# Expert stages entered half by half: normalisation, routing, scatters and shared expert split into two token halves

**Profile.** How to read it: one execution, slowest core, us unless ns; L and a number is a source line. 1 busy time by engine, 2 the same in 40 slices (tenths; PEclk the granted TensorE clock), 3 DMA queues, 4 the chain that set the end, 5 groups by cost and what they waited for, 6 DMA issues and landing times. The chain is left out here.

```text
span 1367.8 us, 23382 instructions
## 1 busy us (share of the span) xinstructions
PE 1226.2 (90%) x7476; PEld 1064.7 (78%) x7476; DVE 831.2 (61%) x2025; ACT 817.4 (60%) x1782; POOL 778.6 (57%) x657
## 2 busy tenths in 40 slices
PE   6899999999977699995999999999999986859994
PEld 4688888888856476763899999999999985647772
DVE  5767777777767232336777777777776766523332
ACT  4777777777734133342877877777778764213331
POOL 4156766666524535662576777667777641635663
PEclk9999999999979799997999999999999999969997
DMA  2255756664329536653222222122222015825666
GB/s 100 55 153 144 178 127 160 145 159 94 74 68 266 166 52 140 109 87 104 59 60 58 72 64 69 54 55 61 64 74 65 20 43 154 259 86 85 108 111 134
DMA packets 95815, 141.42 MB, mean 103 GB/s; under 512 B 8505, under 2 KB 79161, under 8 KB 93881
## 3 DMA queue, kind: packets, MB, share of 16 engines
q1 hardware_dynamic: 76896, 99.49, 28.1%
q0 software_dynamic: 16608, 21.37, 9.4%
q10 hardware_dynamic: 2232, 19.56, 4.8%
HBM read 99.72 MB, written 40.68 MB: 103 GB/s over the span
## 5 line engine op out<-in xcount | busy, mean ns | idle before, releaser
L1208 POOL DMA_INDIRECT sums_d<-e_y,xg x94 | 146.0, 1554 | 139.1 <-ACT e_y L1146 126.4
L406 POOL TENSOR_TENSOR ms_a<-m_a,ms_a 128x384 fp32r<-128x384 f32 x128 | 130.2, 1017 | 99.7 <-ACT ms_a L402 99.6
L1299 DVE COPY e_hT<-ps 88x256 f32<-88x256 f32 x94 | 39.6, 421 | 152.4 <-PE ps L1077 118.0
L1064 PE MATMUL ps<-w,e_xT 128*128 (+1 forms) x376 | 128.4, 464 | 0.8 <-ACT e_xT L1132 0.6
L833 DVE TENSOR_TENSOR m_a<-ps,e_a 128x384 f32<-128x384 f32 x128 | 71.1, 555 | 70.1 <-PE ps L272 67.5
L270 PE MATMUL ps<-xn_hi,aw_hi 128*128 128x512 f32 x256 | 107.8, 421 | 1.9 <-DVE bmat_lo L765 1.9
L406 POOL TENSOR_TENSOR ms_b_lo<-m_b,ms_b_hi 128x384 fp32r<-128x384 f32 x64 | 64.8, 1013 | 77.6 <-ACT ms_b_hi L402 77.6
L272 PE MATMUL ps<-xn_hi,aw_lo 128*128 128x512 f32 x256 | 101.5, 396 | 0.0
L271 PE MATMUL ps<-xn_lo,aw_hi 128*128 128x512 f32 x256 | 101.3, 396 | 0.0
L406 POOL TENSOR_TENSOR qk_lo<-qf,qk_hi 128x512 fp32r<-128x512 f32 x64 | 84.2, 1337 | 24.5 <-ACT qk_hi L402 24.5
L1087 PE MATMUL ps<-w,e_hT 88*128 (+1 forms) x376 | 97.3, 382 | 0.0
(11 more groups left out here) (311 smaller groups left out, 4507.7 us busy)
## 6 DMA issues: line engine op xcount, KB each, us to landing
rows_a<-a_rows_d SPq DMA_DIRECT2D x64, 256.0 KB, 4.9
xg<-slots_d SPq DMA_DIRECT2D x94, 138.0 KB
w<-moe_up ACTq DMA_DIRECT2D x8, 1408.0 KB
slots_d<-slot_init SPq DMA_DIRECT2D x10, 1104.0 KB, 8.5
wconv_raw<-b_conv SPq DMA_DIRECT2D x16, 513.0 KB, 3.6
aw_raw<-a_heads SPq DMA_DIRECT2D x32, 256.0 KB, 2.9
wvo_raw<-b_vo SPq DMA_DIRECT2D x16, 512.0 KB, 3.6
rows_b<-b_rows_d SPq DMA_DIRECT2D x32, 256.0 KB, 4.9
```

The source lines that it names most:

```text
L406: return nc.gpsimd.tensor_tensor(dst[1], src, f32(dst[0]), ALU.subtract).then_inc(sem(done_sem), 1)
L1064: ins = nc.tensor.matmul(ps[:, 2 + t % 2, 0:2 * E_HIDDEN], e_xT[:, t % 2, k], weights_of(w13, t, at_w, k * 2 * E_HIDDEN, 2 * E_HIDDEN), st ...
L1208: nc.gpsimd.indirect_dma_start(sums_d[f][t % CHAINS], bass.IndirectOffsetOnAxis(ap=xg[:, t % XG, ROW_ID:ROW_ID + 1].bitcast(U32), axis=0), ...
L1299: nc.vector.tensor_copy(e_hT[0:HALF_E, t % 2], ps[0:HALF_E, 4 + t % 2, 0:2 * P].rearrange("p (j m) -> p j m", j=2)).then_inc(sem("e_hT"), 1)
```

**Old kernel.**

| what | before |
|---|---|
| time, median of 3 runs | 1368.99 us (1368.58 to 1371.93) |
| the profiled execution | 1370.1 us, span 1367.8 us |
| TensorE busy | 1226.2 us, 90% of the span |
| VectorE busy | 831.2 us, 61% |
| ScalarE busy | 817.4 us, 60% |
| GpSimd busy | 778.6 us, 57% |
| scatters of rows to the slot tables | 64.7 us in the 64 of one line's group, mean 1.011 us |
| adds to the tables of sums | 146.0 us in 94 |

**Computes.**

```python
x = x + attn_a(layernorm(x))     # x: 4 x 256 tokens x 256; 32-head state-space layer
x = x + ffn(layernorm(x))        # expert stage 0
x = x + attn_b(layernorm(x))     # 16-head gated linear attention with a causal convolution
x = x + ffn(layernorm(x))        # expert stage 1, the same weights
def ffn(x):                      # 1024 tokens, 16 experts of width 176, shared expert of width 704
    shared = silu_and_mul(x @ shared_gate_up_w.T) @ shared_down_w.T
    shared = shared * sigmoid(x @ sgate_w.T)
    topk_w, topk_ids = top_k(softmax(x @ gate_w.T), 4)
    for e in range(16):          # a sum over the four chosen experts of each token
        coef = sum(where(topk_ids == e, topk_w, 0))
        acc += (silu_and_mul(x @ w13[e].T) @ w2[e].T) * coef
    return shared + acc
```

**Patch.** The first half of the tokens is normalised inside the last phase of the first layer, and inside the last head of the second. For this the last head makes half of its values itself. The square root moves from ScalarE to VectorE as an integer guess and three Newton steps. Choosing, ranking and slots run once for each half; the scatters of a half wait for the slots of that half only. The shared expert's steps are ordered by half. The experts' weights are requested by the SP queue after the shared expert's tiles 2 and 3, instead of by ScalarE's queue. The shared result and x are stored in one table of sums, so the end adds two tables instead of adding each to x. The loads for the second layer, five together behind tile 20, go out one or two at a time behind tiles 16, 20, 24 and 28.

```diff
+        def norm_guess_dve(step, c):
+
+            v, r, t = (norm_cols(a, c) for a in (ln_v, ln_r, ln_t))
+            step(nc.vector.tensor_scalar(v, norm_cols(ln_mv, c)[:, :, 1], EPS, None, ALU.add))
+            step(nc.vector.tensor_scalar(t.bitcast(I32), v.bitcast(I32), 1, None, ALU.arith_shift_right))
+            step(nc.vector.tensor_scalar(r.bitcast(I32), t.bitcast(I32), -1.0, float(ROOT_GUESS), ALU.mult, ALU.add))
+
+        def norm_root_dve(step, c, steps):
+
+            v, r, t = (norm_cols(a, c) for a in (ln_v, ln_r, ln_t))
+            for _ in range(steps):
+                step(nc.vector.tensor_tensor(t, r, r, ALU.mult))
+                step(nc.vector.scalar_tensor_tensor(t, t, -0.5, v, ALU.mult, ALU.mult))
+                step(nc.vector.scalar_tensor_tensor(r, t, 1.5, r, ALU.add, ALU.mult))
...
+        def a_norm_dve(dve, step, n):
+
+            if n == 7:
+                dve.wait_ge(sem("x_updated1"), 2 * (PHASES - CHUNKS) + 1)
+                norm_stats_dve(step, range(0, 2))
+            if n == 9:
+                x_final(dve, 1, 0)
+                norm_stats_dve(step, range(2, 4))
+            if n == 10:
+                norm_mean_dve(step, blocks_of(0))
+                norm_guess_dve(step, 0)
+            if n == 11:
+                norm_root_dve(step, 0, ROOT_STEPS)
+            if n in (12, 13):
+                norm_scale_dve(range(2 * n - 24, 2 * n - 22))
...
+        SEQUENCE = [(0, 0), (1, 0), (0, 1), (1, 1)] + [(i, c) for i in range(2, S_TILES) for c in range(CHUNKS)]
...
+        def f_second_pe(pe, f):
+
+            if f == 0:
+                f_up_pe(pe, f, 1)
+                f_down_pe(pe, f, 0)
+                norm_pe(pe, 1, 1)
+                f_ranks_pe(pe, f, 0)
+                f_logits_pe(pe, 1, f, 1)
+            else:
+                norm_pe(pe, 3, 1)
+                f_up_pe(pe, f, 1)
+                f_logits_pe(pe, 3, f, 1)
+                f_ranks_pe(pe, f, 0)
+                f_down_pe(pe, f, 0)
+
+        def f_pe(pe, f):
+
+            f_second_pe(pe, f)
+            f_up_part_pe(pe, f, 2, 0)
+            f_turn_pe(pe, f, 1)
+            f_up_part_pe(pe, f, 2, 1)
+            f_down_pe(pe, f, 1)
+            f_up_part_pe(pe, f, 3, 0)
+            f_ranks_pe(pe, f, 1)
+            f_up_part_pe(pe, f, 3, 1)
+            for j in range(4, HIDDENS):
+                f_up_pe(pe, f, j)
+                f_down_pe(pe, f, j - 2)
+            for j in range(HIDDENS - 2, HIDDENS):
+                f_down_pe(pe, f, j)
             f_experts_pe(pe, f)
...
         def f_pool(pool, n, f):
...
             pool.wait_ge(sem("slots_ready"), 16 * len(INITS))
-            routed(pool, "dve", f, "slots")
             for b in range(BLOCKS):
+                if b % CHUNK_BLOCKS == 0:
+                    routed(pool, "dve", f, f"slots{b // CHUNK_BLOCKS}")
                 for k in range(TOP_K):
                     nc.gpsimd.indirect_dma_start(slots_d[f], bass.IndirectOffsetOnAxis(ap=slot4_i[:, b, k:k + 1], axis=0),
                                                  rows[:, b, :], None).then_inc(sem("slots_stored"), 16)
...
         def f_dve(dve, n, f):
             step = stepper(dve)
...
+            f_zero_dve(step)
+            f_weights_dve(dve, f, 0, step)
+            f_slots_dve(dve, f, 0, step)
+            if f == 1:
+                f_h_dve(dve, f, 1)
+            f_choose_dve(dve, f, 1, step)
+            f_h_dve(dve, f, 2)
+            f_mask_dve(dve, f, 1, step)
+            f_weights_dve(dve, f, 1, step)
+            f_slots_dve(dve, f, 1, step)
...
         def f_last_dve(dve, n, f, c):
             dve.wait_ge(sem(f"sums_loaded{c}"), 16 * CHAINS * (f + 1))
...
+            for b in range(2 * c, 2 * c + 2):
+                half = slice(HALF * b, HALF * (b + 1))
+                nc.vector.tensor_tensor(of_batch_x(b), sums[:, 0, half], sums[:, 1, half], ALU.add
+                                        ).then_inc(sem(f"x_updated{n + 1}"), 1)
...
+        def f_sp(sp, n, f):
+            for i in range(2):
+                gu_split(sp, f, i)
+                d_split(sp, f, i)
+                f_tile_sp(sp, i + 2)
+            sp.wait_ge(sem("ln_norm"), BLOCKS * (n + 1))
+            for g in range(W_GROUPS):
+                span = slice(g * GROUP_E * E_STRIDE, (g + 1) * GROUP_E * E_STRIDE)
+                sp.dma_start(w13[:, span], moe_up[:, span]).then_inc(sem(f"w_loaded{g}"), 16)
+                sp.dma_start(w2[0:HALF_E, span], moe_down[:, span]).then_inc(sem(f"w_loaded{g}"), 16)
+            for i in range(2, S_TILES - 2):
+                gu_split(sp, f, i)
+                d_split(sp, f, i)
+                f_tile_sp(sp, i + 2)
             sp.wait_ge(sem("slots_stored"), 16 * BLOCKS * TOP_K * (f + 1))
             for t in range(TILES):
+                if t == X_STORE:
+                    sp.wait_ge(sem("f_shared"), BLOCKS * (f + 1))
+                    sp.dma_start(sums_d[f][X_CHAIN][0:TOKENS, :].rearrange("(b p) m -> p b m", p=P), x[:]
+                                 ).then_inc(sem("x_stored"), 16)
...
+                if f == 0 and t in B_EARLY:
+                    b_first_sp(sp, B_EARLY.index(t))
...
+        def b_last_dve(dve, h, p, step):
+
+            for b in range(2):
+                b_exponents_dve(dve, h, b)
+            b_score_dve(dve, h, 0)
+            b_values_dve(dve, h, p, 2)
+            b_score_dve(dve, h, 1)
+            b_values_dve(dve, h, p, 3)
+            for b in range(2, BATCH):
+                b_exponents_dve(dve, h, b)
+            for b in range(2):
+                b_value_dve(dve, h, b)
+                b_score_dve(dve, h, 2 + b)
+            norm_dve(dve, 3, 0)
+            b_value_dve(dve, h, 2)
+            b_value_dve(dve, h, 3)
+            x_final(dve, 3, 1)
+            norm_stats_dve(step, blocks_of(1))
+            norm_lo_dve(dve, 3, 0)
+            norm_mean_dve(step, blocks_of(1))
+            norm_guess_dve(step, 1)
+            norm_root_dve(step, 1, ROOT_STEPS)
+            norm_scale_dve(blocks_of(1))
+            f_choose_dve(dve, 1, 0, step)
+            f_h_dve(dve, 1, 0)
+            f_mask_dve(dve, 1, 0, step)
+            norm_lo_dve(dve, 3, 1)
```

More of the change, by code:

```diff
@@ L219, in build_layer @@
[L219 to L226, removed]
@@ L236, in build_layer @@
[L236 to L243, removed]
@@ new lines, in build_layer @@
+        beyond = at_byte("beyond", Z + 71392, [P, CHUNK_BLOCKS, EXPERTS])
+        slot_top = at_byte("slot_top", Z + 71648, [P, BLOCKS, 8])
+        slot4_i = at_byte("slot4_i", Z + 71904, [P, BLOCKS, TOP_K], U32)
+        over = at_byte("over", Z + 72032, [P, EXPERTS, 7])
+        more = at_byte("more", Z + 72480, [P, EXPERTS])
+        more_slot = at_byte("more_slot", Z + 72544, [P, EXPERTS])
+        more_lim = at_byte("more_lim", Z + 72608, [P, EXPERTS])
+        shift = at_byte("shift", Z + 72672, [P, EXPERTS])
@@ L378, in norm_dve, with norm_scale_dve @@
             step(ins)
[L379 to L386, removed]
+        ROOT_GUESS, ROOT_STEPS = 0x5F3759DF, 3
+        def norm_guess_dve(step, c):
[9 more added lines that the diff above has]
+                step(nc.vector.scalar_tensor_tensor(r, t, 1.5, r, ALU.add, ALU.mult))
+        def norm_scale_dve(blocks):
             for b in blocks:
@@ L434, in a_pe @@
             a_value_pe(pe, ALL_UNITS - 1)
-        LAST_OUT = (3, 5)
+        LAST_OUT = (4, 5)
+        LAST = PHASES - 1
+        OUT_AT = {p: OUT_UNITS for p in range(PHASES)} | {LAST: (6, 8)}
+        LO_AT = {p: LO_UNIT for p in range(PHASES)} | {LAST: 2}
+        YS_AT = {p: YS_UNIT for p in range(PHASES)} | {LAST: 4}
         def a_last_pe(pe):
@@ L603, in a_act, with a_first_f_act @@
                 a_phase_act(act, p)
+        def a_first_f_act(act, n):
+            if n == 5:
+                f_rw_act(act, 0)
+            if n in (6, 7):
+                f_up_weights_act(act, 0, n - 6)
+            if n in (10, 11):
+                f_down_weights_act(act, 0, n - 10)
         def a_last_act(act):
-            for b in range(2):
-                a_lo_act(act, 2 * PHASES - 1, b)
+            a_lo_act(act, 2 * PHASES - 1, 0)
+            norm_hi_act(act, 1, 0)
+            a_lo_act(act, 2 * PHASES - 1, 1)
+            a_y_act(act, PHASES - 1)
         def a_project_act(act, q):
@@ new lines, in f_turn_pe, with by_block, f_ranks_pe @@
+        def f_turn_pe(pe, f, c):
+            pe.wait_ge(sem("f_lgT"), CHUNKS * f + c + 1)
+            for i in range(CHUNK_BLOCKS):
+                b = c * CHUNK_BLOCKS + i
+                ins = nc.tensor.transpose(ps[:, ROUTE_BANK[c], i * LOGITS:(i + 1) * LOGITS], lgT[0:LOGITS, b * P:(b + 1) * P],
+                                          ident[0:LOGITS, 0:LOGITS])
+            ins.then_inc(sem("f_route_pe"), 1)
+        def by_block(t):
+            return t.rearrange("p e b -> p b e")
+        def f_ranks_pe(pe, f, c):
+            routed(pe, "dve", f, f"sofar{c}")
```

(106 more changed lines are left out.)

711 lines of the change are left out of this document (369 added, 342 removed).

**Estimate beforehand.** TensorE was taken as the limit through heads and expert tiles, but not at the two expert-stage entries. Entries 30 to 40 us, loads about 5, end about 1, less Newton about 1: about 40 us, giving 1328 us, between 1311 and 1346.

**Effect.** The edit cost 1.2% of the run time.

The changed kernel took 1384.2 us (median; 1381.51 to 1390.16) where the kernel before took 1369.06 us beside it. The ratio is 1.0119, with a 95% interval of 1.01 to 1.0138: slower by about 15 us, where 41 us less had been forecast. The profiled execution took 1381.67 us.

A forecast was written before the change was run, and what follows sets the result against it.

The forecast's parts named there:

- The scatters would start 15 us earlier, and so would the expert tiles.: At each expert-stage entry: slots ready some 15 us earlier, scatters end about 15 us earlier; 15 to 20 us gained per entry.
- TensorE's instructions come late while the scatters run.: Second entry, before the change: eight matmuls in a 10 us stretch at half clock, with 1.72 us pieces of "issue".
- The shared expert starts earlier, and its third tile no longer queues for 12.56 us.: At the entries: earlier shared expert, no 12.56 us queueing with the experts' weights; counted within 15 to 20 us per entry.
- The first half's normalisation overlaps the layer ahead.: At the entries: first half's normalisation and routing run beside the layer ahead, so its slots come some 15 us earlier.
- The Newton steps take about 1 us.: In the normalisation: the Newton steps cost about as much as the single add at the end gives, about 1 us.
- The dip at 530 us: Loads for the second layer: spreading them returns a 3.1 us dip and the lower clock after it, about 5 us.
- The end: At the kernel's end: the single add gives about 1 us.
- The rival: At both entries: scatters starve TensorE earlier, tiles 4 and 5 stall it 12.56 us or more; about 1376 us, chance 0.04.

**Why the prediction was wrong: the shared expert, not the scatters, sets the start of the expert tiles.**

**The main cause.** The change made TensorE's way through the normalisation and the shared expert longer at both entries, and that way, not the train of scatters, decides when the expert tiles can start. With all scatters taken out of both kernels the changed one took 1341.8 us and the one before 1322.7 us, a loss of 1.3% of the time before, against 1.2% (15 us) with scatters in place. Without scatters the first expert tile came 13.8 us later in the first entry, 7.3 of them since the layer ahead ended later, and 8.5 us later in the second. With scatters it was 9.6 us in the first entry, 8.8 of them from the layer ahead, and 5.1 us more in the second. The largest part that a run could move is a load that comes too late: the shared expert's fifth tile stands behind the experts' 9.7 MB of weights and was split 14.4 and 15.9 us after its request (all of this without scatters). The kernel before had that queue too, of 13.1 and 12.3 us, but it requested the tile earlier and TensorE had other work. In the changed kernel TensorE waited 4.3 and 5.8 us for it, and its granted clock was at half for 6.8 us around each wait. Requesting the last two tiles ahead of the weights brought the first expert tile forward by 9.9 and 8.2 us, but no run turned this into time, since the reads of the expert tiles then queued behind the weights and kept TensorE waiting for 29.3 and 21.5 us. It is not the only way to lose the time: with the early normalisation undone as well, that tile met no queue in the first entry, and the first expert tile was still 12.6 us later there than in the kernel before; what makes it so late stays open. That the order of the shared expert by halves costs something of its own is a rival that no run took alone.

**"The scatters would start 15 us earlier, and so would the expert tiles."** This step failed twice. The first scatter started only 6.0 us earlier in the first entry and 4.7 us in the second. And the start is worth nothing: when all scatters of the changed kernel were held back by 14 and 19 us, it took 1378.7 us, no longer than the 1384.2 us with the early start. The prediction also took half of the 41.5 us for 32 scatters; the 41.5 us are the whole 32 of a stage. An earlier end of the train (5.8 us in the second entry) met a shared expert that was not done.

**"TensorE's instructions come late while the scatters run."** This was right, and should have been carried further. If the engines hardly move in the second half of a train of some 40 us, the shared expert's work done by then is what counts. Before, it trickled there: 10 matmuls began from 1200 to 1215 us, and in the second entry 83 of the 288 of the shared expert were through when the train began and 210 when it ended. After, only 45 and 120 were, ScalarE stood still for 29.7 us with VectorE and TensorE waiting behind it for 29.5 and 19.0, and 31.2 us of work were left instead of 14.5. The train itself costs no more than before: taking it out saved 3.4% in the kernel before and 3.3% in the changed one. Shifting the train earlier against the shared expert only moved the work from ahead of it to behind it.

**"The shared expert starts earlier, and its third tile no longer queues for 12.56 us."** It did not start earlier where it counted: TensorE's first matmul of it came 1.1 us earlier in the first entry and 6.0 us later in the second (1147.03 us against 1141.05). The load of 12.56 us is the fourth tile's, counted from one. That tile no longer queued, but the fifth still did, as it had before (without scatters 14.4 and 15.9 us from its request to its split, in the kernel before 13.1 and 12.3), and now TensorE waited for it (4.3 and 5.8 us). Relieved at one tile and left at the next, the queue gained nothing here. With scatters in place the fifth tile shows it otherwise: it was requested at 1207.98 us only, behind a split for which ScalarE was held, where the kernel before had split it at 1183.72 us. How the whole kernel's 15 us divide among queue, standstill and half clock was not isolated by a run.

The weights were in the way of what another queue asked for, too. With the weights on ScalarE's queue, without scatters, the store of x (1 MB) on the SP queue took 33.4 and 25.7 us from request to landing, where it takes 5.1 us in the changed kernel, and the read of an expert tile requested behind it kept TensorE waiting for 29.3 and 21.5 us.

**"The first half's normalisation overlaps the layer ahead."** It overlapped in time, but VectorE, which does it, was not free: the last phase of the first layer ended 8.8 us later, and the second half's low parts came 13.4 us later in the first entry and 11.1 us later in the second. In the second entry the first half's statistics began no earlier than before (1131.18 us against 1130.94). This looked like the whole cause and is not: put back as before, the kernel took 1337.7 us without scatters, where the changed one took 1341.8, and 1391.0 with them, more than the changed kernel's 1384.2.

**"The Newton steps take about 1 us."** In the second entry the first half took 7.7 us from its statistics to its scaling (1131.18 to 1138.85 us) where it had taken 3.1. With GpSimd's splits held back, in a run without scatters, it took 4.2 us. The steps themselves are thus 1.1 us a half, but the prediction left out what runs beside them.

**What was right.** The dip at 530 us went (TensorE busy 10.00 of 10 us, where it had been 6.88) and the first stage's expert tiles took 120.7 us instead of 124.0: 3.3 us of the 5 counted. The end, from the last expert result to the end of the span, went from 20.1 to 19.3 us: 0.8 us of the 1 counted.

**The rival.** The sentence on the other side named scatters that starve TensorE earlier with more of the shared expert to run, and the last two tiles stalled behind the weights, and put it at 1376 us, 8 us from the 1384.2 measured. It got a chance of 0.04. The first is what the whole kernel shows, but the loss is as large with no scatter at all, so that its figure came near is in part luck. Of the second, the fifth tile's queue is what the runs without scatters show; it was not new, since both tiles stood behind the weights before too. Its conditions could be read in the rows and the diff; that the shared expert, not the train, ended last at the entry could too: before, the last scatter started at 1210.64 us, and TensorE had 14.5 us of shared expert left when it ran freely again.

**What to carry to other kernels.**

Before an early start of one chain is counted as a gain, look in the trace for the other chain that ends at the same join, and ask what the early start does to it: here the scatters were early by 5 us and the shared expert late by 10. Look at what the engine that takes overlapped work is doing there (here VectorE was not idle, and the layer ahead ended 8.8 us later), and follow a big load that is moved in a queue to every small load that now stands behind it (here, without scatters, one was split 14.4 and 15.9 us after its request). To find which chain sets a join, take one chain out of both kernels: if the loss stays, that chain is not what makes it (here 1.3% without the scatters, 1.2% with them).

**What the runs showed of the hardware.**

While a train of 32 indirect scatters ran, one every 1.27 us, ScalarE and TensorE were held up, TensorE in the later part of the train: in the second entry of the changed kernel, with the train from 1165.48 to 1205.84 us, it began 27 matmuls from 1180 to 1185 us, 5 in the next 5 us, one in the 5 after them, and then waited until 1209.44 us for what needs ScalarE's split. ScalarE began that split at 1207.05 us, 1.2 us after the last scatter had ended, though the matmuls that it waits for were through at 1181.35 us. Without scatters the same split followed its matmuls by 0.09 us in both entries (441.21 us after 441.12, and 1166.22 after 1166.13). In the first entry, with scatters, it was held for 9.1 us (448.88 to 457.97) and went on before the train ended. In the kernel before TensorE began 30 matmuls from 1180 to 1185 us and 10 from 1200 to 1215, with up to 1.73 us of "issue" between two. That VectorE was held too is not shown: in the second entry it had only the split to wait for. Scatters with 80 bytes a row, instead of 1,104, took as long and gave no time back, in a single run. What in the chip they hold up is open: the trace names only "issue" and "remote".

VectorE's operations of 4 columns took up to seven times as long beside a GpSimd operation on whole tiles. From the timeline of the changed kernel:

```profile
1133.56 1.28 POOL L425 TENSOR_TENSOR fgu_lo<-fw_raw,fgu_hi 128x512 fp32r<-128x512 f32 x1
1133.66 1.20 DVE L382 TENSOR_SCALAR ln_t<-ln_v 128x4 int32<-128x4 int32 x1
1135.48 1.26 POOL L425 TENSOR_TENSOR fgu_lo<-fw_raw,fgu_hi 128x512 fp32r<-128x512 f32 x1
1135.58 1.18 DVE L389 TENSOR_TENSOR ln_t<-ln_r 128x4 f32<-128x4 f32 x1
1137.67 0.16 DVE L389 TENSOR_TENSOR ln_t<-ln_r 128x4 f32<-128x4 f32 x1
```

The same operation (L389) takes 1.18 us when it falls into GpSimd's split and 0.16 us after it, and it ends with the split (1136.76 us against 1136.74). With GpSimd's splits held back, in a run without scatters, L382 took 0.17 us in place of 1.20, and L389 took 0.16. What holds the small operation back beside the split is not shown.
